# The router's weight sum kept from local attention, one product on GpSimd, centres subtracted batch by batch

### Which function is being tuned?

```python
def _L0_ffn_ref(x, Wg, W1, b1, W2, b2):          # x is already layer-normalised
    logits = jnp.einsum('bsh,eh->bse', x, Wg)     # 8 experts
    Sm = jnp.swapaxes(jax.nn.softmax(logits, axis=-1), 1, 2)
    G, I = jax.lax.top_k(Sm, 128)
    ex = jnp.take_along_axis(x[:, None, :, :], I[..., None], axis=2)
    h1 = jax.nn.gelu(jnp.einsum('bekh,ehf->bekf', ex, W1) + b1[None, :, None, :])
    out = G[..., None] * (jnp.einsum('bekf,efh->bekh', h1, W2) + b2[None, :, None, :])
    return jnp.zeros_like(x).at[jnp.arange(b)[:, None, None], I].add(out)

x = x + _L0_attn_a_ref(_layernorm(x), ...)        # local attention
x = x + _L0_ffn_ref(_layernorm(x), ...)           # routing and experts, first time (m2)
x = x + _L0_attn_b_ref(_layernorm(x), ...)        # spectral attention
x = x + _L0_ffn_ref(_layernorm(x), ...)           # second time (m4)
```

### What does the change do?

The weight sum that local attention computes moves to a tile that lives through the kernel (`R.wg_sum`), and both routings read it there. The routings' own load of Wg, two transposes, two accumulated products, two copies and the memset of ones are gone; the copy of the turned biases b1 on ScalarE now comes behind the first five normalised tiles. The product of the sum with shift goes from VectorE to GpSimd, ahead of GpSimd's first normalised tile, and VectorE waits for it after its own product with rstd. In local attention the subtraction of the centres from the logits, one VectorE instruction over 128 x 512 at the very end, becomes eight GpSimd instructions over 128 x 64, one for each batch of eight tiles; seven of them stand in GpSimd's loop and the eighth behind it.

```diff
--- before.py
+++ after.py
@@ -283,7 +283,6 @@
         w_parts = sb("w_parts", [P, 2, 2, QUARTERS, F], F32R)
         b1_rows, b1 = sb("b1_rows", [E * NF, P]), sb("b1", [P, E * NF])
         b2_raw, b2 = sb("b2_raw", [P, HID]), sb("b2", [P, 2, HID])
-        wgT = sb("wgT", [P, HC, E])
         gate, index = sb("gate", [P, E, BATCH]), sb("index", [P, E, BATCH], U32)
         zero = sb("zero", [P, 1], U32)
         ban = [ps(f"bank{i}") for i in range(8)]
@@ -310,15 +309,13 @@
         RING = 16
         with Stage(nc, tag + "r") as rt:
             xn = rt.sb("xn", [P, RING, HID])
-            wg_rows = rt.sb("wg_rows", [E, HID])
-            wg_sum, ones = rt.sb("wg_sum", [P, E]), rt.sb("ones", [P, P])
             L, Lx, Lsum = rt.sb("L", [P, NT, E]), rt.sb("Lx", [P, NT, E]), rt.sb("Lsum", [P, NT])
             SC = rt.sb("SC", [P, HALF])
             top, where = rt.sb("top", [P, K]), rt.sb("where", [P, K], U32)
             ends, wheref, rowbase = rt.sb("ends", [P, K]), rt.sb("wheref", [P, K]), rt.sb("rowbase", [P, 1])
             back, pick = rt.sb("back", [P, 2, ROWS]), rt.sb("pick", [P, 3, ROWS])
-            names = """loaded step var_ready std_ready scaled act_xn pool_xn wg_turned wg_ready wg_summed sum_ready shifted exped soft turned
-                       sc_ready softmax_step found valued ends_turned back_ready b1_turned b1_ready ones_ready""".split()
+            names = """loaded step var_ready std_ready scaled act_xn pool_xn centred shifted exped soft turned
+                       sc_ready softmax_step found valued ends_turned back_ready b1_turned b1_ready""".split()
             r_ = {name: rt.sem(name) for name in names}
             if with_weights:
                 qkv, wo = rt.sb("qkv", [P, 3 * HC, HID]), rt.sb("wo", [P, HC, HID])
@@ -339,7 +336,6 @@
             with nc.Block() as block:
                 @block.sync
                 def _(sp):
-                    sp.dma_start(wg_rows[:], A["L0_ffn_Wg"]).then_inc(r_["loaded"], 16)
                     sp.dma_start(b1_rows[:], A["L0_ffn_b1"].rearrange("e (f p) -> (e f) p", p=P)).then_inc(r_["loaded"], 16)
                     sp.dma_start(rowbase[:], C["row_base"]).then_inc(r_["loaded"], 16)
                     for q in range(QUARTERS):
@@ -372,16 +368,8 @@

                 @block.tensor
                 def _(pe):
-                    pe.wait_ge(r_["loaded"], 48)
-                    for c in range(HC):
-                        last = nc.tensor.transpose(ban[6][:, c * E:(c + 1) * E], wg_rows[:, c * P:(c + 1) * P], R.ident[0:E, 0:E])
-                    last.then_inc(r_["wg_turned"], 1)
+                    pe.wait_ge(r_["loaded"], 32)
                     nc.tensor.transpose(ban[7][:, 0:E * NF], b1_rows[:], R.ident[0:E * NF, 0:E * NF]).then_inc(r_["b1_turned"], 1)
-                    pe.wait_ge(r_["wg_ready"], 1)
-                    pe.wait_ge(r_["ones_ready"], 1)
-                    for c in range(HC):
-                        last = nc.tensor.matmul(ban[5][:, 0:E], ones[:], wgT[:, c, :], start=(c == 0), stop=(c == HC - 1))
-                    last.then_inc(r_["wg_summed"], 1)

                     pe.wait_ge(r_["soft"], 1)
                     by_half = L[:].rearrange("p (j h b) e -> p j h b e", j=TB // 2, h=2)
@@ -428,12 +416,6 @@
                 @block.scalar
                 def _(act):
                     std_of_var(nc, act, R, r_["var_ready"], r_["std_ready"])
-                    act.wait_ge(r_["wg_turned"], 1)
-                    nc.scalar.copy(wgT[:].rearrange("p c e -> p (c e)"), ban[6][:, 0:HC * E]).then_inc(r_["wg_ready"], 1)
-                    act.wait_ge(r_["b1_turned"], 1)
-                    nc.scalar.copy(b1[:], ban[7][:, 0:E * NF]).then_inc(r_["b1_ready"], 1)
-                    act.wait_ge(r_["wg_summed"], 1)
-                    nc.scalar.copy(wg_sum[:], ban[5][:, 0:E]).then_inc(r_["sum_ready"], 1)
                     act.wait_ge(r_["scaled"], 1)

                     def normalize(i):
@@ -446,6 +428,8 @@
                     early, split_at = 5, 20
                     for i in mine[:early]:
                         normalize(i)
+                    act.wait_ge(r_["b1_turned"], 1)
+                    nc.scalar.copy(b1[:], ban[7][:, 0:E * NF]).then_inc(r_["b1_ready"], 1)
                     act.wait_ge(r_["shifted"], 1)
                     nc.scalar.activation(Lx[:], Lx[:], ACT.Exp).then_inc(r_["exped"], 1)
                     for j in range(TB // 2):
@@ -485,14 +469,12 @@

                 @block.vector
                 def _(dve):
-                    nc.vector.memset(ones[:], 1.0).then_inc(r_["ones_ready"], 1)
                     layernorm_scales(nc, dve, R, r_["step"], r_["var_ready"], r_["std_ready"])
                     nc.vector.memset(R.turnstile[:], 0.0).then_inc(r_["scaled"], 1)
                     c = Chain(dve, r_["softmax_step"])
                     by_tile = [P, NT, E]
-                    dve.wait_ge(r_["sum_ready"], 1)
                     c.then(nc.vector.tensor_tensor(Lx[:], R.L[:], R.rstd[:, :, None].broadcast_to(by_tile), ALU.mult))
-                    c.then(nc.vector.tensor_tensor(L[:], wg_sum[:, None, :].broadcast_to(by_tile), R.shift[:, :, None].broadcast_to(by_tile), ALU.mult))
+                    dve.wait_ge(r_["centred"], 1)
                     c.then(nc.vector.tensor_tensor(L[:], L[:], Lx[:], ALU.add))
                     c.then(nc.vector.tensor_reduce(Lsum[:], L[:], AX_X, ALU.max))
                     nc.vector.tensor_tensor(Lx[:], L[:], Lsum[:, :, None].broadcast_to(by_tile), ALU.subtract).then_inc(r_["shifted"], 1)
@@ -520,7 +502,7 @@
                     nc.vector.tensor_copy(ends[upper], top[upper, ::-1]).then_inc(r_["valued"], 1)
                     c.then(nc.vector.tensor_copy(wheref[lower], where[lower, :]))
                     c.then(nc.vector.tensor_copy(wheref[upper], where[upper, ::-1]))
-                    dve.wait_ge(r_["loaded"], 48)
+                    dve.wait_ge(r_["loaded"], 32)
                     nc.vector.tensor_scalar(wheref[:], wheref[:], rowbase[:, 0:1], None, ALU.add).then_inc(r_["found"], 1)

                     def by_expert(ap):
@@ -540,6 +522,9 @@
                 def _(pool):
                     Stage.clear_finished(pool)
                     pool.wait_ge(r_["scaled"], 1)
+                    by_tile = [P, NT, E]
+                    nc.gpsimd.tensor_tensor(L[:], R.wg_sum[:, None, :].broadcast_to(by_tile), R.shift[:, :, None].broadcast_to(by_tile), ALU.mult
+                                            ).then_inc(r_["centred"], 1)

                     def normalize(i):
                         if i >= RING:
@@ -2493,7 +2478,7 @@
         ps_pT = ps("ps_pT", [P, 4, P])
         ps_o = ps("ps_o", [P, 2 * HID])
         wg_rows, ones = sb("wg_rows", [E, HID]), sb("ones", [P, P])
-        wg_sum, before, centre = sb("wg_sum", [P, E]), sb("before", [P, NT, E]), sb("centre", [P, NT, E])
+        before, centre = sb("before", [P, NT, E]), sb("centre", [P, NT, E])

         x_loaded = [sem(f"x_loaded{b}") for b in range(BATCH)]
         loaded, w_done, w_ready = sem("loaded"), sem("w_done"), sem("w_ready")
@@ -2643,7 +2628,7 @@
                 nc.scalar.copy(bv_all[:, ROW:RAW], ps_S[:, 0, 4:5]).then_inc(w_ready, 1)
                 nc.scalar.copy(wv[:, :, HID:ROW], ps_S[:, 0, E:3 * E].rearrange("p (c e) -> p c e", c=HC)).then_inc(w_ready, 1)
                 nc.scalar.copy(bv_all[:, HID:ROW], ps_S[:, 0, 3 * E:4 * E]).then_inc(w_ready, 1)
-                nc.scalar.copy(wg_sum[:], ps_S[:, 0, 4 * E:5 * E]).then_inc(w_ready, 1)
+                nc.scalar.copy(R.wg_sum[:], ps_S[:, 0, 4 * E:5 * E]).then_inc(w_ready, 1)
                 deviations(0)

                 def copy_xT(i):
@@ -2773,9 +2758,6 @@
                             scales(g)
                     if i >= 7:
                         next_stats(i - 7)
-                dve.wait_ge(L_ready, NT)
-                dve.wait_ge(centre_ready, len(GROUPS))
-                nc.vector.tensor_tensor(R.L[:], R.L[:], centre[:], ALU.subtract)

             @block.gpsimd
             def _(pool):
@@ -2797,12 +2779,17 @@
                     nc.gpsimd.tensor_scalar(mask_row[:, i % 4], mask[:], v[:, i % 4, ROW:RAW], None, ALU.add).then_inc(mask_ready, 1)
                     nc.gpsimd.tensor_scalar(before[:, i], v[:, i % 4, RAW:WIDE], R.var[:, i:i + 1], None, ALU.mult).then_inc(before_ready, 1)

+                def centre_logits(b):
+                    pool.wait_ge(L_ready, TB * (b + 1))
+                    tiles = slice(b * TB, (b + 1) * TB)
+                    nc.gpsimd.tensor_tensor(R.L[:, tiles], R.L[:, tiles], centre[:, tiles], ALU.subtract)
+
                 def centres(g):
                     a, b = GROUPS[g]
                     if g == 0:
                         pool.wait_ge(w_ready, 8)
                     nc.gpsimd.tensor_tensor(centre[:, a:b], R.mean[:, a:b, None].broadcast_to([P, b - a, E]),
```

(10 more changed lines are left out.)

### What did one profiled run look like?

How to read it: one execution, slowest core, us unless ns; L and a number is a source line. 1 busy time by engine, 2 the same in 40 slices (tenths; PEclk the granted TensorE clock), 3 DMA queues, 4 the chain that set the end, 5 groups by cost and what they waited for, 6 DMA issues and landing times. The chain is left out here.

```text
span 3770.5 us, 116189 instructions
## 1 busy us (share of the span) xinstructions
PE 3479.7 (92%) x44738; PEld 3107.1 (82%) x44738; DVE 2376.8 (63%) x6505; ACT 2133.8 (57%) x6562; POOL 1515.2 (40%) x2283
## 2 busy tenths in 40 slices
PE   8948999799849999799999999999988999999998
PEld 7838999677729999799898999989976877777777
DVE  6774555688765554455544444444446899999994
ACT  3345555455446555344444444444444888888895
POOL 3444665210035665344444444444446222222215
PEclk9979999899969999899999999999999999999999
DMA  3143443511153443300000000000000000000002
GB/s 123 39 144 99 93 92 60 146 47 52 50 186 92 93 93 71 101 3 3 3 3 3 3 3 3 3 3 3 3 6 16 2 2 2 2 2 2 2 2 94
DMA packets 137902, 164.64 MB, mean 44 GB/s; under 512 B 11392, under 2 KB 127264, under 8 KB 137376
## 3 DMA queue, kind: packets, MB, share of 16 engines
q1 hardware_dynamic: 112800, 123.81, 10.2%
q0 software_dynamic: 24576, 33.57, 5.3%
HBM read 97.18 MB, written 60.16 MB: 42 GB/s over the span
## 5 line engine op out<-in xcount | busy, mean ns | idle before, releaser
L2328 ACT ACTIVATE wa_S<-wa_S,wa_top 128x256 f32<-128x256 f32 x1024 | 512.5, 508 | 105.3 <-DVE wa_top L2396 104.3
L1912 DVE TENSOR_TENSOR so_raw<-so_rows,so_masks 128x1024 f32<-128x1024 f32 x256 | 313.5, 1225 | 227.4 <-PE so_rows L1612 219.8
L2396 DVE CUSTOM_DVE_ANT_0 wa_S<-wa_bank,wa_band 128x256 f32<-128x256 f32 x1024 | 366.8, 419 | 10.8 <-issue 10.1
L1991 POOL TENSOR_TENSOR so_more<-so_compact,so_head 128x384 f32<-128x384 f32 x224 | 185.4, 828 | 337.9 <-PE so_bankC L1694 307.9
L2245 PE MATMUL wa_bank<-ident,wa_S 128*128 128x128 f32 x2048 | 284.5, 277 | 29.3 <-ACT wa_probT L2335 28.7
L2245 PEld LDWEIGHTS wa_bank<-ident,wa_S 128*128 128x128 f32 x2048 | 229.8, 141 | 71.9 <-ACT wa_S L2328 35.7
L1901 DVE SCALAR_TENSOR_TENSOR so_compact<-so_compact,so_bankX 128x96 f32<-128x96 f32 x192 | 48.8, 254 | 356.1 <-PE so_bankX L1730 356.1
L1828 ACT COPY so_O<-so_bankC 128x128 f32<-128x128 f32 x256 | 68.4, 267 | 307.8 <-PE so_bankC L1694 307.8
L1996 POOL TENSOR_TENSOR so_OT<-so_O,so_OT 128x128 fp32r<-128x128 f32 x256 | 117.5, 459 | 307.8 <-ACT so_OT L1834 307.8
L626 POOL DMA_INDIRECT sum_dram<-y,rows x128 | 223.8, 1748 | 29.4 <-issue 27.1
L704 ACT ACTIVATE m4e_hT<-m_bank,m4e_bias 128x256 fp32r<-128x256 f32 x256 | 126.1, 493 | 151.4 <-PE m_bank L656 144.3
(11 more groups left out here) (451 smaller groups left out, 10065.9 us busy)
## 6 DMA issues: line engine op xcount, KB each, us to landing
m_w_raw<-in_L_ffn_W_dram SPq DMA_DIRECT2D x64, 512.0 KB, 3.8
sum_dram<-X SPq DMA_DIRECT2D x16, 1024.0 KB, 4.5
X<-sum_dram SPq DMA_DIRECT2D x16, 1024.0 KB, 7.7
X<-in_L_attn_a_x_dram SPq DMA_DIRECT2D x8, 1024.0 KB, 11.8
xn_dram<-m2r_xn SPq DMA_DIRECT2D x16, 512.0 KB, 4.5
sp_gx<-gate_dram SPq DMA_DIRECT2D x64, 128.0 KB, 2.7
xn_dram<-m4r_xn SPq DMA_DIRECT2D x16, 512.0 KB, 4.7
out_dram<-X SPq DMA_DIRECT2D x8, 1024.0 KB, 4.4
```

The lines of the kernel that those rows point to most:

```text
L1912: nc.vector.tensor_tensor(AB[:, t % 2].rearrange("p h m t -> p h (m t)"), rows4[:, :, 0:2 * P], masks[:].rearrange("p m t -> p (m t)")[:, ...
L1991: nc.gpsimd.tensor_tensor(state[:, t % UT], compact[:, t % UT, :, None, :].broadcast_to([P, 3, HG, DK]), head[:, None, :, None].broadcast_ ...
L2328: nc.scalar.activation(S[:, n % 2, z], S[:, n % 2, z], ACT.Exp, bias=top[:, n % 2, z:z + 1], scale=-1.0, accum_out=sums[:, i % 2, SET * c ...
L2396: nc.vector.tensor_tensor_reduce(out=S[:, n % 2, z], in0=bS[g][:, eo * SPAN:(eo + 1) * SPAN], in1=band[:], scale=-(D ** -0.5), scalar=3e38 ...
```

### How long did it take before?

| what | value |
|---|---|
| time, median of 3 runs | 3776.21 us |
| time of the profiled execution | 3772.48 us |
| its span | 3770.5 us |
| mean granted TensorE clock | 0.967 |
| busy share: PE, PEld, DVE, ACT, POOL | 92%, 82%, 63%, 57%, 40% |
| local attention ends, first routing begins (first row of its stage) | about 232.9 us |
| first routing's indices complete | 286.0 us |
| second routing begins | 1070.5 us |
| second routing's indices complete | 1123.1 us |

### What was predicted before the run?

The prediction took TensorE to bound the kernel as a whole, and VectorE's path to the experts to bound both routings. Gains of 0.65 + 2.4 + 0.6, about 3.7 us of 3776.21, gave 3772.5 us, between 3767.5 and 3777.

### Did it help?

About level: a run takes 0.24% less time than it did.

The changed kernel takes 3766.61 us (median of 10 runs, 3764.01 to 3769.80) against 3776.18 us before (10 runs beside it, 3773.47 to 3779.41). The ratio is 0.9976 with a 95% interval of 0.9967 to 0.9986, so 9.1 us are gone, with 5.3 to 12.5 us as the bounds. The profiled execution took 3764.01 us, with a span of 3761.8 us and a mean granted clock of 0.968.

What follows compares the result with a forecast made beforehand.

Steps and rivals of the forecast that it cites:

- three terms: Gains of 0.65 us ending local attention, 2.4 us in the first routing and 0.6 us in the second, about 3.7 us.
- What bounds the kernel where the change acts: In both routings the path to the experts runs through VectorE, with a wait for ScalarE's exponential; TensorE has nothing to do.
- should come off the total: Because TensorE idles in both routings, whatever their path to the experts gains was expected to shorten the whole kernel.
- The end of local attention, 0.65 us: VectorE's final subtraction of 0.67 us goes; its last eighth on GpSimd fits beside the last statistics, saving 0.65 us.
- The first routing, 2.4 us: Without the wait for the weight sum VectorE gains over 3 us; ScalarE, starting 2.35 us earlier, decides: 2.4 us.
- The second routing, 0.6 us: GpSimd's late product allows 0.9 us at most; the last stores of normalised tiles seem to hold the end: 0.6 us.
- The seven subtractions hidden in GpSimd's waits: Inside local attention the seven subtractions in GpSimd's loop should hide in its waits for VectorE, costing nothing.
- The strongest way to the other side: Each of seven subtractions delays its tile's mask row, VectorE and TensorE by a microsecond: 7 us lost, ending at 3779.5 us.

### Why was the prediction wrong?

The prediction was 3772.5 us (3767.5 to 3777), a gain of 3.7 us put together from three terms; the kernel came to 3766.61 us, 9.1 us faster than before (5.3 to 12.5) and just below the range. **The main cause of the measured gain is where the tiles of the expert stages lie in SBUF, a thing that the prediction did not look at.** The change keeps the weight sum in a resident tile of 32 bytes and drops a tile of 64 bytes from the mixtures (the turned Wg), and that moves the experts' weights and their inputs 64 bytes nearer to each other. In the changed kernel each pair of batches takes 11.73 us instead of 11.83 to 11.86 us, and the two expert stages together 724.2 and 725.9 us in two traces instead of 729.9 and 730.4 us: 4 to 6 us, more than all that the prediction added up. With the instructions of before and only the tiles moved, the period was 11.73 us, the expert stages took 727.1 us and the kernel was 3.4 us faster (0 to 6.8). With the changed instructions and every tile at its old address the period was 11.83 and 11.85 us and the kernel only 1.9 us faster (5.3 faster to 1.5 slower). With the changed instructions and all the experts' tiles moved up together by 32 bytes, so that they kept their old distances, it was 11.88 and 11.86 us and the kernel 4.9 us faster (1.1 to 8.3).

Point by point:

- *What bounds the kernel where the change acts.* Right for the first routing: VectorE and then ScalarE lead to the experts. The step that failed stands right behind it: what the routing path gains "should come off the total", and nothing else was counted. The missing term, put at nothing without a reason, is the places, some 5 us in TensorE's own stages.
- *The end of local attention, 0.65 us.* Right: from VectorE's last write of a tile of logits to the routing's first statistics it was 2.41 us and is 1.68 us, a gain of 0.73 us.
- *The first routing, 2.4 us.* Right in size and in what decided: from VectorE's first statistics to the exponential it was 9.51 us in all three traces with the old instructions and 7.11 or 7.12 us in all five with the new ones, and ScalarE was the last to be ready. One step on the way missed. VectorE was to gain over 3 us and to wait 0.3 us for GpSimd's product, estimated at 1.1 to 1.3 us. The product took 1.46 us, VectorE waited 1.03 us and gained 2.5 us. In the changed kernel's trace it was ready 0.18 us before ScalarE, so it was luck that the longer wait cost nothing.
- *The second routing, 0.6 us.* Wrong in size, though the prediction named what holds the end. The exponential does come 1.1 us earlier, and the indices were complete 0.3 to 1.1 us sooner in the stage. But the stage ends with the landing of the last stores, which in all five traces with the new instructions came 0.9 us before the experts' second GpSimd instruction. The stage took 54.6, 55.0 and 55.9 us with the old instructions and 54.9 to 58.1 us with the new ones. No gain shows, and the mean of these few traces is 1 us longer. Whether the new work makes it longer stays open: GpSimd's first normalised tile comes 1.2 us later and the second store was issued 8.4 us into the stage instead of 7.4 us, but the third came after 13.7 us instead of 14.8 us.
- *The seven subtractions hidden in GpSimd's waits.* Right: from local attention's first mask row to the start of VectorE's last statistics it takes 200.2 to 200.4 us in all eight traces. The strongest way to the other side, 7 us lost there, did not happen.

The time that the traces show adds up to about 3.1 us in and before the first routing, nothing in the second and about 5 us in the experts. The places alone were timed at 3.4 us and the work without the faster products at 1.9 and 4.9 us, so the two halves make 5.3 to 8.3 us where both together gave 9.1 us (5.3 to 12.5). The intervals overlap: the timed runs alone don't say which half is the larger, the traces do, and whether anything is missing is open. Two candidates were only seen. Second-order attention took, from its first cast to its last copy on ScalarE, 1264.3, 1265.4 and 1263.5 us in the three traces with its old addresses and 1261.9 to 1263.2 us in the five with all its tiles 32 bytes higher. And spectral attention had 30 to 42 us at half speed, and its length went from 368.9 to 373.7 us with that in kernels that are the same there, so a single pair of traces can seem to gain or lose 4 us. The Trainium skill, "TensorE: Matmul & The Clock Gate", in "What's actually happening", calls the point at which the clock rises behind a kernel's start run-variable. These traces show such a change in the middle of the kernel: of two traces of the kernel before, one has a half-speed stretch at 840.0 us and none at 754.3 us, the other the reverse.

### What carries over to other kernels?

Here one small tile made resident and another dropped moved every tile allocated behind them. Where TensorE bounds a later stage, list the addresses before and after, and time the move alone: the old instructions at the new addresses, and the new ones at the old. Hold the distances between the tiles, not one address: with 32 unused bytes that put the inputs back to their old places and left the weights at their new ones, the changed kernel's products became faster still and it took 3759.93 us. And the routing path that was ready earlier gained nothing where the stage ended with the last landing of stores; look at what ends the stage, not at what ends the path that was shortened.

### What did the runs show of the hardware?

The experts' products of 128 x 256 (fp32r), with their weight loads beside them, differ by one to two per cent with the places of their operands. By the shifts in bytes of the weights and of the inputs against before, the second product took 280 ns at (0, 0), 281 at (+32, -32), 280 at (+32, +32) and 277 at (+32, 0); the first took 284 to 286, 282 to 284, 285 and 282 ns. The distance between the two groups of tiles fits all four, the absolute address modulo 64 bytes does not. That it acts between the two operands of a product, and not between another pair of tiles across the groups, was not separated. Why one distance is better was not tried either. The Trainium skill, "TensorE: Matmul & The Clock Gate", in "Step-by-step: what each phase is for", says that TensorE has two independent read ports, so that loading the next weights takes no SBUF bandwidth from the running product. No run here tells which reader loses time. But a product whose length changes with the distance between its two operands' tiles (277 to 281 ns) does not look wholly independent of the other read, and where the two differ the measurement decides.

GpSimd's product of two broadcast operands over 128 x 512 took 1.46 us in the first routing, where VectorE's own product ran beside it, and 1.06 us in the second, where it began after VectorE's had ended. That these differ by VectorE's reads was not tried.
